# Reordering TensorE's products ahead of a bidirectional scan, and more dummy products ahead of an attention's turns

### Which function is being tuned?

```python
# for each direction d (1 is the reversed sequence), channels 512 = 4 chunks of 128
x = silu(causal_conv(x, conv_w, conv_b))              # 512 x 256
x_dbl = einsum("bdl,ed->bel", x, x_proj_w)            # 96 x 256: dt, B, C   ("x projection")
delta = softplus(einsum("brl,dr->bdl", x_dbl[:, :64], dt_w) + dt_b)   # ("delta products")
h = exp(delta * A) * h + delta * B * x                # scan over l, 16 states
y = sum_n h * C + x * D;  out = y * silu(z)
...
# second cross attention: 4 heads, 256 queries, 512 keys
attn = softmax(where(mask, q @ k.T, -max));  out = (attn @ v) @ Wo.T + bo
```

### Which lines change?

Silu and the x projection of direction 1 take the chunks in the order 0, 2, 3, 1. TensorE's delta products of direction 0 stand ahead of the x projection of direction 1, which now shares bank 6 with that of direction 0. The transpose of direction 0's B stands ahead of the delta products of direction 1, and VectorE's copy of it ahead of its products of delta and x. The second attention has 16 dummy products in place of 8.

```diff
+SILU_ORDER = ((0, 1, 2, 3), (0, 2, 3, 1))
@@ ScalarE
             for d in range(2):
-                for c in range(CH):
+                for c in SILU_ORDER[d]:
                     conv_silu(d, c)
@@ TensorE
             def x_proj(d):
-                for c in range(CH):
-                    pe.wait_ge(s["xc_ready"], d * CH + c + 1)
-                    last = pe.matmul(BK[6 + d][0:XD, 0:SEQ], xp_w[:, d, c, :], xc[d][:, c, :], start=c == 0, stop=c == CH - 1)
+                for i, c in enumerate(SILU_ORDER[d]):
+                    pe.wait_ge(s["xc_ready"], d * CH + i + 1)
+                    last = pe.matmul(BK[6][0:XD, 0:SEQ], xp_w[:, d, c, :], xc[d][:, c, :], start=i == 0, stop=i == CH - 1)
                 last.then_inc(s["xproj_mm"], 1)
...
             x_proj(0)
             pe.wait_ge(s["proj_in_1"], 32)
-            x_proj(1)
             pe.wait_ge(s["xdbl_saved"], 1)
             dt_products(0)
+            x_proj(1)
+            b_turned(0)
             pe.wait_ge(s["xdbl_saved"], 2)
             pe.wait_ge(s["conv_sum"], 2 * (CH - 1))
             dt_products(1)
-            b_turned(0)
...
-                        keep_warm(3 if quad < PAIRS else 8, turned_in(quad))
+                        keep_warm(3 if quad < PAIRS else 16, turned_in(quad))
@@ VectorE
             for d in range(2):
                 dve.wait_ge(s["xproj_mm"], d + 1)
-                dve.tensor_copy(xdbl[0:XD, d, :], BK[6 + d][0:XD, 0:SEQ]).then_inc(s["xdbl_saved"], 1)
+                dve.tensor_copy(xdbl[0:XD, d, :], BK[6][0:XD, 0:SEQ]).then_inc(s["xdbl_saved"], 1)
...
+            bt_saved(0)
             for h in range(2):
                 soft_times_x(h)
-            bt_saved(0)
```

### What does the profiler show before the change?

The page is one execution under the profiler, slowest core; times in us unless marked ns, Lnnn a source line. Parts: engine busy times, 40 slices in busy tenths (PEclk is TensorE's granted clock), DMA queues, the critical chain, the costliest instruction groups (busy, mean ns, idle before and its releaser), DMA issues.

```text
span 204.9 us, 3532 instructions; the slowest of 8 cores (202.1 to 204.9 us)
## 1 busy us (share of the span) xinstructions
PE 186.4 (91%) x1297; PEld 143.7 (70%) x1297; DVE 147.9 (72%) x233; ACT 133.8 (65%) x324; POOL 115.5 (56%) x130
## 2 busy tenths in 40 slices
PE   7875999989989998999999999999879999969994
PEld 5543767787978787788988886676555578446573
DVE  2286169999999899999999647963786455585422
ACT  3464589995599999999988523354487234484171
POOL 1578039999999989999999841400233020063020
PEclk9999699999999999999999999999999999999999
DMA  6490699998230004000000000000000000000001
GB/s 135 77 245 11 191 207 320 346 343 314 69 106 0 0 0 157 0 2 3 0 0 3 0 0 0 3 2 0 0 0 3 2 3 0 0 0 0 3 0 51
DMA packets 2802, 13.30 MB, mean 65 GB/s; under 512 B 330, under 2 KB 994, under 8 KB 2530
## 3 DMA queue, kind: packets, MB, share of 16 engines
q1 hardware_dynamic: 2786, 13.09, 22.0%
HBM read 12.80 MB, written 0.29 MB: 64 GB/s over the span
## 4 chain that ended last, share of the span: by engine, by line
PE 56%; DVE 18%; ACT 10%; POOL 7%; issue 4%; DMA 3%; SPq 0%; DVEq 0%; ACTq 0%; POOLq 0%
PE ps L997 9%; PE ps L1016 8%; DVE state L1517 7%; DMA inproj_sb<-inproj_dram 3%; PE ps L1242 3%; ACT soft_region L662 2%; POOL xc_region L428 2%; PE ps L1317 2%; ACT delta_region L718 2%; PE ps L890 2%; PE ps L1364 2%; PE ps L985 2%; PE ps L1100 2%; PE ps L957 2%; DVE stats_sb L1604 1%
## 5 line engine op out<-in xcount | busy, mean ns | idle before, releaser
L462 POOL TENSOR_TENSOR ro_region<-state,b_region 128x1024 f32<-128x1024 f32 x20 | 47.3, 2371 | 0.8 <-PE ps L1016 0.4
L662 ACT ACTIVATE soft_region<-delta_region,a_neg 128x255 f32<-128x255 f32 x96 | 40.4, 520 | 0.0
L997 PE MATMUL ps<-head_sb,inject 128*128 128x128 f32 x256 | 33.9, 275 | 3.0 <-DVE state L1517 1.9
L1517 DVE TENSOR_TENSOR_SCAN state<-soft_region,ps 128x1024 f32<-128x1024 f32 x16 | 35.9, 2274 | 0.8 <-ACT soft_region L662 0.5
L997 PEld LDWEIGHTS ps<-head_sb,inject 128*128 128x128 f32 x256 | 28.6, 141 | 7.8 <-issue 4.8
L1016 PE MATMUL ps<-head_sb,ro_region 128*128 128x128 f32 x256 | 33.3, 274 | 0.0
L1016 PEld LDWEIGHTS ps<-head_sb,ro_region 128*128 128x128 f32 x256 | 28.5, 141 | 2.7 <-issue 2.7
L504 POOL TENSOR_TENSOR x_sb<-x_sb,rows 128x512 f32<-128x512 f32 x4 | 5.2, 1294 | 33.4 <-DVE ro_region L1597 19.2
L450 POOL TENSOR_SCALAR inject<-inproj_sb,bt 128x512 f32<-128x512 f32 x34 | 23.1, 693 | 0.1
L1517 DVE TENSOR_TENSOR_SCAN soft_region<-soft_region,ps 128x1024 f32<-128x1024 f32 x8 | 18.1, 2268 | 1.4 <-ACT soft_region L662 1.4
L593 ACT ACTIVATE inject<-inproj_sb,bt 128x512 f32<-128x512 f32 x28 | 18.9, 735 | 0.0
(11 more groups left out here) (287 smaller groups left out, 356.3 us busy)
## 6 DMA issues: line engine op xcount, KB each, us to landing
layers_sb<-layers_dram SPq DMA_DIRECT2D x1, 4072.0 KB, 29.9
context_sb<-context_dram SPq DMA_DIRECT2D x1, 2517.0 KB, 18.2
b_region<-c_scratch SPq DMA_DIRECT2D x2, 768.0 KB, 8.4
inproj_sb<-inproj_dram SPq DMA_DIRECT2D x2, 512.0 KB, 6.4
b_region<-c_scratch SPq DMA_DIRECT2D x2, 512.0 KB, 5.9
proj_sb<-proj_dram SPq DMA_DIRECT2D x2, 256.0 KB, 4.1
b_region<-c_scratch SPq DMA_DIRECT2D x2, 256.0 KB, 4.3
rows<-rows_dram SPq DMA_DIRECT2D x1, 512.0 KB, 29.9
```

Of the source, the lines that this page charges most:

```text
L462: pool.tensor_tensor(chunks(readout[:, step % RO, :]), chunks(state[step % HBUF]), c_rows[:, n:n + 1, :].broadcast_to([P, CH, SEQ]), ALU.m ...
L662: last = act.activation(chunks(decay[step % DBUF])[:, c, lo:hi], chunks(delta[d])[:, c, lo:hi], ACT.Exp, scale=a_neg[:, d, at:at + 1])
L997: last = pe.transpose(INJECT[step % 2][:, c * SEQ + t * P:c * SEQ + (t + 1) * P], inject[:, step % INJ, t * DIN + c * P:t * DIN + (c + 1) ...
L1517: dve.tensor_tensor_scan(state[step % HBUF][:, lo:hi][:, way], decay[step % DBUF][:, lo:hi][:, way], INJECT[step % 2][:, lo:hi][:, way], 0 ...
```

### How fast was the old version?

| what | us |
|---|---|
| median of three runs | 206.8 |
| the profiled execution's own time | 206.72 |
| its span on the slowest core, core 0 (core by core 202.1 to 204.9) | 204.9 |
| TensorE busy on core 0 | 186.4 (91%) |
| VectorE, ScalarE, GpSimd busy on core 0 | 147.9, 133.8, 115.5 |
| core 0, copy of direction 0's projection out of its bank | 18.34 to 18.75 |
| core 0, end of GpSimd's conv of direction 1 | 19.83 |
| core 1, ScalarE's table load ahead of Softplus | 20.98 to 22.26 |
| one Softplus of 512 columns, both cores | 0.60 |
| granted clock of 20 to 24 us, cores 0 and 3; the six others | 0.57; 1.00 |
| granted clock of 182 to 184 us, core 7 | 0.50 |
| core 7, the 8 dummies; TensorE's idle time after them | 1.05; 1.39 |
| core 0, start of VectorE's statistics of the context | 42.13 |
| core 0, context load: issue, and time to landing | 21.51, 18.2 |

### Did it help?

About level: a run takes 0.38% less time than it did.

The changed kernel takes 205.91 us (median of 20 executions), the kernel before 206.66 (20 executions). The ratio is 0.9962, 95% interval 0.9946 to 0.9978: 0.38%, or 0.79 us, faster. Forecast were 205.4 us and 1.4 us less; the time lies in the range of 204.4 to 206.5, the gain is little more than half of the forecast one.

The account below looks back on a forecast made before the run. TensorE was taken as the limit where the change acts. Core 1 stays near 203.6 us, core 0 falls from 204.9 to 202.5 to 203.6; the slowest near 203.5, 1.4 us less, gives 205.4 us, range 204.4 to 206.5.

Parts of the forecast that it names:

- The gap would be filled and would keep the clock: Ahead of direction 1's remaining projection, direction 0's delta products fill TensorE's idle 1.9 us, assumed to keep core 0's clock.
- The order worth 0.9 us to a core at full clock: First scan step: its first turn starts near 24.65 us, 0.9 us earlier than on core 1 before.
- The wait for the context would take a part of it: Before VectorE's context statistics, the load wait leaves core 1 almost no gain and core 0 some 1.3 to 2.4 us.
- The dummies would not set the end: Longer dummies fit in idle time and at best mend core 7's clock, which doesn't set the end.
- 205.4 us, with no core that decides the time at a lost clock: Whole kernel: slowest core near 203.5 us, 1.4 us under 204.9, so 205.4 us; chance 0.95 for within 2%.
- the strongest way to slower: A core waiting for its context loses its clock elsewhere, 1.7 us over core 1's 203.6: 207.1 us; no separate chance given.

### Why was the prediction right about the time, and half wrong about how it comes about?

**The main cause.** Two things make the 0.79 us. (1) TensorE keeps its clock. Before, in each of 44 executions at least one of the eight cores shows a mean clock of 0.993 or less over its span, which in the traces is a fall to half speed for a while. It is 141 of 352 cores in all, and in 41 executions such a core was the slowest. The traces show it at two places, behind the idle 1.9 us ahead of direction 1's x projection, where it costs a core 1.7 us, and behind the 1.4 us that follow the 8 dummies of the last attention, where it costs 1.1. After the change it is 6 of 144 cores. With both places filled with dummies and no product moved, it was 4 of 96, and the kernel stood at 0.9979 of the time before (95% interval 0.9953 to 1.0006): 0.21%, some 0.43 us. (2) The first scan comes 0.67 us sooner on a core at full clock, of which about half reaches the end. Two pairs of kernels with the context statistics where they were differ in the order alone: 0.9979 and 0.9962 with both places filled, 0.9993 and 0.9975 with the first filled and 8 dummies in the attention. Each time that is 0.17 or 0.18%, some 0.36 us (by medians 0.32 and 0.39). The intervals within a pair overlap, so the split rests on the pairs agreeing and on the traces below. That 0.43 and 0.36 add up to 0.79 proves nothing, as 0.9962 is a member of the first pair.

**The gap would be filled and would keep the clock: right.** On cores at full clock the time from the copy of direction 0's projection to the first scan fell from 10.95 to 10.28 us, and on those that had lost the clock from 12.67 to 10.28. The trace shows what comes before the fall: TensorE idle for 1.9 us, then six passes in 2.80 us where another core of the same execution took 1.54, and a granted clock of 0.57 from 20 to 24 us, which is a mix of the levels of 1.2 and 2.4 GHz. This agrees with the Trainium skill, "TensorE: Matmul & The Clock Gate", section "What's actually happening": "the default state is throttled, and activity releases the throttle". The section says too that the point at which the clock rises at the start varies from run to run; here it was which cores fell that changed from execution to execution.

**The order worth 0.9 us to a core at full clock: mis-sized, it is 0.67.** The sum took the hand-offs too short. On core 1 the first turn starts 6.80 us after the end of the copy before the change and 6.19 after it, 0.61 sooner instead of 0.91. The first delta product starts 0.15 us after the end of the copy that it waits for (19.01 against 18.86), not 0.04, and the eight passes of direction 1's projection take 1.89 us from first start to last end, not the 1.75 that was given to them. That is 0.25 of the 0.30 that is missing.

**The wait for the context would take a part of it: right, but not all.** Foreseen was that a core such as core 1, which waits before the change, gains almost nothing from the order. Core 1 took 185.25 us from the copy to the end before the change and 184.65 after it. Its load was issued 3.2 us after the copy both times, but took 19.3 us before and 18.7 after, and that is the 0.6 us. So the mechanism held; what the forecast had wrong was to take the one load's time as fixed and as that of every core. In all six traces that have the statistics at step 3, a core at full clock waits with the old order if its load takes 19.3 us or more, and with the new one if it takes 18.5 or more. Over these traces, the cores that kept their clock took 185.11 us from the copy to the end with the old order (26 cores, 9 of which waited for the load) and 184.75 with the new one (15 cores, 11 of which waited). So 0.36 of the 0.67 us arrives. Core 0, which had lost its clock, was to gain 1.3 to 2.4 us and gained 2.35 (186.56 to 184.21). With the statistics one step later no core waits and 0.65 us of the order arrives: 185.26 against 184.61. That pair took 205.56 and 204.90 us.

**The dummies would not set the end: wrong.** The prediction took from one trace that core 7, which lost its clock in the last attention, ended at 203.8 and so 1.1 us before core 0, and gave the 16 dummies nothing. In another execution the same loss falls on the core that is last anyway. With the new order and only 8 dummies, a core that had lost its clock was the slowest in 9 of 12 executions, and the kernel took 206.15 us instead of 205.91 (ratios of 0.9975 and 0.9962, whose intervals overlap). Nor is either cure enough alone: with 16 dummies and the old order the ratio was 0.9988, with the first gap filled and 8 dummies 0.9993, and in 10 of 11 executions of each the slowest core was one that had lost its clock. The trace of each shows the loss at the place left uncured and at that alone.

**205.4 us, with no core that decides the time at a lost clock: right for two executions in three.** The 12 without such a core have a median of 205.45 us, the 6 with one 206.75. The case that the prediction named as the strongest way to slower, a clock lost elsewhere and 207.1 us, is in kind what happened in those six. That the median of all stayed at 205.91, inside the range, owes to their being a third and not half. The step that failed is the silent one, that the new order and the dummies end the losses. They make them rare, and the slowest of eight cores turns a rare loss on a core (4%) into a common one in an execution (a third). So the forecast gain of 1.4 us came out at 0.79; the 12 executions alone stand 1.2 us under the 206.66 of before. That these meet the forecast so closely is in part luck: in the profiled one the slowest core stood at 203.7 us, near the 203.5 foreseen, but it was core 5, while core 1, from which that figure was taken, stood at 203.1.

**What stays open.** Where those six executions lose their clock isn't known, as none of them was traced. With the statistics later, none of 88 cores lost it, with them early and both gaps filled 10 of 240. That would fit a loss in the wait for the context, where TensorE stands idle for 1.43 us on a core that waits (core 5 after the change) and for 0.65 on one that doesn't (core 0), but it wasn't shown. The order itself is several moves (chunks, delta products, the transpose of B and its copy), and none was timed alone.

### What carries over to other kernels?

The time of a kernel on eight cores is that of the unluckiest core: count over all cores and executions how often a core's mean clock falls (here to 0.993 or less, where the others have 0.996 to 1.000), and cure all places where it falls before judging one cure. To place a saving, measure each core from an event that the change can't move (here a copy) to the next fixed point, and look for the load that will be waited for once the work ahead of it is faster. Here moving two small statistics one step later, behind that load, took the ratio from 0.9962 to 0.9917, another 0.45%, though the average core took 184.61 us from the copy to the end where it had taken 184.68.

### What did the runs show of the hardware that was not expected?

- An idle stretch of 1.4 us, right after 8 dummies that kept TensorE busy for 1.05 us, was enough for one core of eight in each of three traces to fall to half clock a little later (180 to 184 us: 0.67, 0.68 and 0.83); the other seven, with the same 1.4 us, kept 1.00. With 16 dummies and 0.52 us idle (core 5 after the change) the same stretch stood at 1.00 on all eight cores of each of five traces.
- The fall comes late. After that idle time the first eight passes still took 1.32 us, as on a core that keeps its clock, and only those behind them took 1.69 to 1.93 instead of 1.23.
- One load of 2517 KB, issued 3.2 us after the same copy, took from 16.7 to 19.0 us on the eight cores of one execution. That spread of 2.3 us is larger than anything the change was to gain on a core that kept its clock.
- After step 4 nothing but the clock moves the rest: 162.2 to 162.5 us on every core at full clock in the six traces with the context statistics at step 3, whatever was done before it.
